# Layer-1 expert sums made channel-major with the weights held in TensorE, and a reordered start of attention

### Which function is being tuned?

```python
x = x + moe_gated(groupnorm(x))     # 1024 tokens x 256 channels, 8 experts, hidden 1024, top 2:
#   y_e = (silu(x @ w1_e) * (x @ w3_e)) @ w2_e ;  out = sum_e gate[:, e] * y_e
t = t + attention(layernorm(t))     # one causal sequence of 1024, 16 heads of 16
t = t + moe(layernorm(t))           # 8 experts, hidden 512, top 2, gelu
```

### What does the change do?

Five things change.

1. **Layer 1, experts 0 to 6.** `down_turned`: the weights stand still (two blocks of 128 channels) and 288 columns of activations move, 6 matmuls a chunk, channel-major sums in banks 4 and 5. After the expert ACT copies both sums to SBUF (`copied_sums`), PE turns them to token-major in bank 6 with 4 and then 2 transposes, within chunks 0 and 1 of the next expert (`turn_sums`), and ACT gates them from there (`gated_sums`) behind chunks 1 and 2. Expert 7 keeps the old form, with bank 7 for the last tile.
2. **Rows.** Gathers from the second expert on and all adds move 32 rows for a tile of 32.
3. **Ones.** The third operand's ones are two POOL memsets, right after layer 1.
4. **PE_ORDER** is another list: four projections first, six before the first `R`, 15 `R` (17 before) and 4 `v` (3) ahead of the first `C`, and 48 filler matmuls (28), of which 15 (0) stand ahead of the first `C`. Fillers ahead of it write bank 4 and wait for nothing.
5. Some semaphores are merged, and one memset of `got` is added at the start.

```diff
+        def down_turned(m, n, f, par, wait_lo):
+            first = m.ups * P
+            for k in range(KC):
+                at = slice(first + k * P, first + (k + 1) * P)
+                for i, w in enumerate((w_hi, w_lo)):
+                    pe.matmul(bank[4 + k][:, 0:n], w[:, f, at], a_hi[:, par, 0:n], start=f == 0 and i == 0, stop=False)
+            wait_lo()
+            for k in range(KC):
+                mm = pe.matmul(bank[4 + k][:, 0:n], w_hi[:, f, first + k * P:first + (k + 1) * P], a_lo[:, par, 0:n],
+                               start=False, stop=f == m.nf - 1)
+            return mm
+        def turn_sums(m, e, tiles):
+            for t, rows_n in tiles:
+                for k in range(KC):
+                    mm = pe.transpose(bank[6][0:rows_n, (t % 2) * C + k * P:(t % 2) * C + (k + 1) * P],
+                                      sums[:, k, t * P:t * P + rows_n], ident[:, :])
+            mm.then_inc(sums_turned, 1)
...
             def down(e, f):
-                if f == 0:
+                if e and turns(m, e - 1):
+                    if f == 0:
+                        pe.wait_ge(sums_copied, e)
+                        pe.wait_ge(s["gy_ready"], e)
+                        turn_sums(m, e - 1, m.tiles[0:2])
+                    elif f == 1:
+                        pe.wait_ge(sums_gated, e)
+                        turn_sums(m, e - 1, m.tiles[2:])
+                elif f == 0:
                     pe.wait_ge(s["gy_ready"], e + 1)
...
+            def copied_sums(e):
+                act.wait_ge(s["a_free"], (e + 2) * m.nf)
+                act.wait_ge(s["gates"], e + 1)
+                act.wait_ge(sums_turned, 2 * e)
+                for k in range(KC):
+                    ins = act.activation(sums[:, k, 0:m.nb], bank[4 + k][:, 0:m.nb], ACT.Copy)
+                ins.then_inc(sums_copied, 1)
...
                     if f == 0:
-                        if not first:
+                        if not first and turns(m, e - 1):
+                            copied_sums(e - 1)
+                        elif not first:
                             gated_outputs(e - 1, 1 - par)
                         split_hi(m, e, m.nf - 2)
                         split_hi(m, e, m.nf - 1)
                     elif f >= 2 and more:
                         split_hi(m, e + 1, f - 2)
+                    if f == 1 and not first and turns(m, e - 1):
+                        gated_sums(e - 1, 1 - par, m.tiles[0:2], sums_gated)
+                    elif f == 2 and not first and turns(m, e - 1):
+                        gated_sums(e - 1, 1 - par, m.tiles[2:], s["gy_ready"])
...
-                for t, _ in m.tiles_of(e):
-                    pool.indirect_dma_start(res_d, bass.IndirectOffsetOnAxis(to_row[:, par, t:t + 1], 0),
-                                            gated_y[:, par, t, :], None, compute_op=ALU.add
+                for t, n in m.tiles_of(e):
+                    pool.indirect_dma_start(res_d, bass.IndirectOffsetOnAxis(to_row[0:n, par, t:t + 1], 0),
+                                            gated_y[0:n, par, t, :], None, compute_op=ALU.add
...
         pool.wait_ge(moe_sems["l0"]["o_left"], 1)
+        for h in range(2):
+            half = k_st[P // 2 * h + P // 4:P // 2 * (h + 1), SCALAR_ONES].rearrange("p b t -> p (b t)")
+            link(pool.memset(half.bitcast(F32), 1.0))
...
-                if n == 2 * NH - 1:
-                    for g in range(EARLY_ONES, STACKS):
-                        ones_of_stack(g)
...
 PE_ORDER = (
-    "ppvpvpvpRRRRRRRRpRpRXRRRRRRRpCvvCRRCRCR3RCR2RCVRVXRCvCRRVRCRRCvCRVvCRVRCRRCVRCRCRVCXRCRVCRRCRVRC"
...
+    "ppppvpp2RRRR3RRRR3RpvX2RRR3R2RRpvvCRCR3R2RCR2RCRVRRCVRR2XCRCRCRVRRCRCvCvRCVvRCRRVRCRCRVCRRCVCRXC"
...
```

More of the change, by code:

```diff
@@ L125, in attention_order @@
         if kind.isdigit():
-            order.append(("keep", int(kind), summing, units_done))
+            order.append(("keep", int(kind), summing, units_done, done["C"] == 0))
             continue
@@ L295, in build, with sum_bank, turns @@
     max_rows = in_experts("max_rows", [P, 2, HALF], F32)
+    sums = got_o[:, :, :].rearrange("p t c -> p (t c)")[:, 0:KC * NB].rearrange("p (k t) -> p k t", k=KC)
+    def sum_bank(t, last):
+        return bank[7] if last and t == NT - 1 else bank[4 + t]
+    def turns(m, e):
+        return m.gated and e < E - 1
     def probs_of(u, step):
@@ L541, in _ @@
         pool.memset(hot_o[:, :, L0.nb:NB], 0.0)
+        link(pool.memset(got[:, :, NT - 1, :], 0.0))
         pool.memset(gated_y[:, :, NT - 1, :], 0.0).then_inc(made, 1)
@@ L766, in up_products, with down_products @@
             return mm
[L768 removed]
+        def down_products(m, tiles, f, par, wait_lo, last=False):
             n = m.ups * P
@@ L773, in down_products @@
                 for i in range(2):
-                    pe.matmul(bank[4 + t][0:rows_n, 0:C], a_hi[:, par, t * P:t * P + rows_n], w_parts[i],
+                    pe.matmul(sum_bank(t, last)[0:rows_n, 0:C], a_hi[:, par, t * P:t * P + rows_n], w_parts[i],
                               start=f == 0 and i == 0, stop=False)
@@ L1014, in _ @@
             elif kind == "keep":
-                n, summing, taken_before = piece[1:]
-                if not summing:
+                n, summing, taken_before, before_cols = piece[1:]
+                if not summing and not before_cols:
                     pe.wait_ge(proj_free, len(PROJS))
@@ L1021, in _ @@
                 for _ in range(n):
-                    pe.matmul(bank[7], zeros[:, :], places[:, 0:HALF], start=not summing, stop=not summing,
+                    pe.matmul(exp_bank[0] if before_cols else bank[7], zeros[:, :], places[:, 0:HALF], start=not summing, stop=not summing,
                               skip_group_check=True)
@@ L1147, in stage, with gated_sums @@
                                    ).then_inc(s["up_free"], 1)
+            def copied_sums(e):
[5 more added lines that the diff above has]
+                ins.then_inc(sums_copied, 1)
+            def gated_sums(e, par, tiles, done):
+                act.wait_ge(sums_turned, 2 * e + (1 if done is sums_gated else 2))
+                act.wait_ge(s["gy_free"], e + 1)
+                for t, rows_n in tiles:
+                    ins = act.activation(gated_y[0:rows_n, par, t, :], bank[6][0:rows_n, (t % 2) * C:(t % 2 + 1) * C],
+                                         ACT.Copy, scale=gate_of[0:rows_n, par, t:t + 1])
+                ins.then_inc(done, 1)
             def gated_outputs(e, par):
@@ L1204, in _ @@
         act.wait_ge(attn_in, 16 * (2 * KC + 2))
-        act.activation(wqkv_hi[:, :, :], wqkv[:, :, :], ACT.Copy).then_inc(wqkv_hi_done, 1)
+        act.activation(wqkv_hi[:, :, :], wqkv[:, :, :], ACT.Copy).then_inc(scalar_ready, 1)
         act.wait_ge(moe_sems["l0"]["o_left"], 1)
-        for g in range(EARLY_ONES):
+        for g in range(SCALAR_ONES):
             ones_of_stack(g)
```

59 lines of the change are left out of this document (35 added, 24 removed).

### What does the profiler show before the change?

One profiled execution on the slowest core, in us unless ns is written; L12 is line 12 of the kernel. 1 busy time (PEld: TensorE's weight loads), 2 busy tenths in 40 slices (PEclk: granted clock), 3 DMA queues, 4 the chain that ended last, 5 costly groups with the idle time before them and its releaser, 6 DMA issues.

```text
span 586.0 us, 10589 instructions
## 1 busy us (share of the span) xinstructions
PE 517.6 (88%) x3726; PEld 386.1 (66%) x3727; DVE 393.1 (67%) x998; ACT 286.7 (49%) x662; POOL 204.3 (35%) x243
## 2 busy tenths in 40 slices
PE   4777999999999997298889999998999799899992
PEld 2456999999999897075445454444345378798882
DVE  3658888788878773365767867767126758767651
ACT  2433444544445432642044567575763047475771
POOL 6052225053251230368050132202110255557745
PEclk9689999999999999595799999999999899799998
DMA  8955467465673520627360032000003355666854
GB/s 311 312 148 179 140 176 197 138 164 153 188 192 119 135 28 1 165 61 143 50 109 2 2 51 58 4 1 2 2 2 103 128 152 127 146 162 143 176 119 46
DMA packets 50185, 66.45 MB, mean 113 GB/s; under 512 B 6400, under 2 KB 37632, under 8 KB 50112
## 3 DMA queue, kind: packets, MB, share of 16 engines
q1 hardware_dynamic: 38320, 48.46, 27.1%
q0 software_dynamic: 11808, 17.25, 16.4%
HBM read 46.62 MB, written 13.70 MB: 103 GB/s over the span
## 4 chain that ended last, share of the span: by engine, by line
PE 69%; DVE 12%; DMA 7%; ACT 5%; issue 4%; POOL 2%; SPq 1%; POOLq 0%; ACTq 0%; DVEq 0%
PE banks L703 21%; PE banks L774 11%; PE banks L1040 6%; PE banks L1010 6%; PE banks L778 5%; PE banks L936 5%; PE banks L943 4%; DVE w_lo L1346 3%; PE banks L709 3%; PE banks L758 2%; DMA got<-rows,from_row 2%; ACT gated_y L1155 2%; DMA rows<-rows 2%; PE banks L1066 1%; ACT w_hi L1099 1%
## 5 line engine op out<-in xcount | busy, mean ns | idle before, releaser
L1235 ACT ACTIVATE probs<-banks 128x512 f32<-128x512 f32 (+3 forms) x192 | 83.7, 489 | 52.5 <-PE banks L1010 51.3
L1610 DVE TENSOR_REDUCE maxes<-banks 128x2 f32<-128x1024 f32 (+2 forms) x96 | 89.7, 956 | 25.7 <-PE banks L943 17.6
L1346 DVE TENSOR_TENSOR w_lo<-stage,w_hi 128x512 fp32r<-128x512 f32 (+1 forms) x200 | 90.8, 504 | 21.6 <-ACT w_hi L1099 20.8
L774 PE MATMUL banks<-w_hi,a_hi 128*128 128x256 f32 (+1 forms) x296 | 79.2, 296 | 7.7 <-DVE a_hi L1444 6.7
L1099 ACT ACTIVATE w_hi<-stage 128x512 fp32r<-128x512 f32 (+1 forms) x200 | 83.5, 483 | 2.3 <-DMA stage<-in_w 2.3
L648 POOL DMA_INDIRECT res<-gated_y,to_row x24 | 38.5, 1602 | 129.6 <-ACT gated_y L1155 106.0
L703 PE MATMUL banks<-xg_hi,w_hi 128*128 128x288 f32 (+2 forms) x328 | 77.9, 319 | 2.7 <-issue 1.6
L774 PE MATMUL banks<-w_lo,a_hi 128*128 128x256 f32 (+1 forms) x296 | 74.5, 281 | 0.0
L703 PE MATMUL banks<-xg_lo,w_hi 128*128 128x288 f32 (+2 forms) x328 | 73.2, 305 | 0.0
L703 PE MATMUL banks<-xg_hi,w_lo 128*128 128x288 f32 (+2 forms) x328 | 73.1, 304 | 0.0
L1138 ACT ACTIVATE sil<-banks 128x288 f32<-128x288 f32 x64 | 26.1, 408 | 75.8 <-PE banks L703 75.8
(11 more groups left out here) (194 smaller groups left out, 819.7 us busy)
## 6 DMA issues: line engine op xcount, KB each, us to landing
stage<-in_w SPq DMA_DIRECT2D x48, 512.0 KB, 5.5
stage<-in_ffn_w SPq DMA_DIRECT2D x36, 256.0 KB, 3.8
rows<-rows SPq DMA_DIRECT2D x2, 1056.0 KB, 6.0
rows<-rows SPq DMA_DIRECT2D x2, 1024.0 KB, 6.7
k_st<-qk_hi POOLq DMA_DIRECT2D x24, 64.0 KB, 3.7
q_st<-qk_hi SPq DMA_DIRECT2D x24, 64.0 KB, 3.3
xT<-in_xT SPq DMA_DIRECT2D x2, 512.0 KB, 4.0
tok<-res SPq DMA_DIRECT2D x2, 512.0 KB, 4.5
```

Source lines behind the costliest of these rows:

```text
L774: pe.matmul(bank[4 + t][0:rows_n, 0:C], a_hi[:, par, t * P:t * P + rows_n], w_parts[i], start=f == 0 and i == 0, stop=False)
L1235: act.activation(probs_of(u, step)[:, j, c0:HALF], exp_bank[n % EXP_BANKS][:, c0:HALF], ACT.Exp, scale=float(C) ** -0.5).then_inc(by_scala ...
L1346: ins = dve.tensor_tensor(lo, src, f32(hi), ALU.subtract)
L1610: dve.tensor_reduce(maxes[:, u % 2, 2 * pr:2 * pr + 2, i % QT, c], out[:, :].rearrange("p (h t) -> p h t", h=2)[:, :, 0:w], AX_X, ALU.max) ...
```

### What were the times without the change?

| | us |
|---|---|
| runs shown | 586.07, 594.36, 605.89 (median 594.36) |
| the profiled execution, whole | 587.57 |
| its span, first to last instruction | 586.0 |
| PE / DVE / ACT / POOL busy | 517.6 / 393.1 / 286.7 / 204.3 |
| layer 1's experts, chain of waits | about 36 to 231.4 |
| attention's matmuls, first projection to last piece | 254.3 to 447.0 |

### Did it help?

Faster: a run takes 4.8% less time than it did.

The changed kernel takes **563.12 us** (median of 4 runs, 561.56 to 565.74) against 594.31 (4 runs, 586.07 to 605.89). The ratio is 0.952, with a 95% interval from 0.942 to 0.963; it compares means and leaves out the run of 605.89, which fell in a slower state. Kernels that keep PE's former list have runs up to 24 us apart, those with the new list mostly within 5; the profiled execution of before (587.57) is one of its shorter ones, that of the changed kernel (563.45) an ordinary one.

What follows compares the result with a forecast made beforehand. PE was taken as the bound in layer 1 and mid-attention, the first `C`'s start as what counts at attention's start. From 587.57, 8.6 for layer 1 and 5.6 for attention came off: 573.4, so 573, range 563 to 586.

Steps and rivals of the forecast that it cites:

- better case: Attention: waits left later on are closed too, giving 565 us in total; chance 0.10.
- Layer 1, -8.6 forecast: Layer 1: 14.1 us saved, less 8.0 for transposes, plus 2.5 of waits given back, a gain of 8.6 us.
- The saving: Layer 1 `down`: six matmuls cost 0.80 instead of 1.06 us a chunk, 14.4 in seven experts, 14.1 after expert 0's wait.
- the price of the transposes: Layer 1: six transposes with stopping and starting cost PE 1.15 us an expert, 8.0 in seven.
- The waits given back: Layer 1: eight waits of `down` for `a_hi`, mostly at chunk 1 of each expert, close and return 2.5 us.
- The rival of dear transposes: Layer 1: transposes cost more than the row says, or DVE eats the gain; gain only 4 to 5, total 578; chance 0.11.
- DVE's slack: Layer 1: two `a_hi` lie 2.14 us apart against 2.39 of a chunk on PE, so DVE keeps up with 0.25 to spare.
- Late adds: Layer 1: later gating makes POOL's adds late for `to_row`, DVE stands in seven experts, total 594; chance 0.04.
- The last add, forecast 0: End of layer 1: the second add still moves 128 rows, landing about when the third did; 0, between 0 and -1.
- The first `C`, forecast 33 us behind the first projection: Attention's start: the first `C` comes after 33 us instead of 40.4, released by the maxima's DMA, 7.5 us earlier.
- the cold rival: Attention's start stays at half clock; attention gains 0.8 us instead of 5.6, total 578.2; chance 0.20.
- Behind the first `C`, forecast +1.85: Attention: two `R` and five fillers more and one `v` less behind the first `C` add 1.85 us.

Runs made afterwards that it cites:

- full-row experiment: The changed kernel with the gathered rows' third tile turned over all 128 rows of its buffer instead of 32; measured 563.53 us.
- maxima-first kernel: The changed kernel with the first unit's maxima copied ahead of the second group's twelve q copies and two `R` moved behind the second `C`; 564.07 us.
- no fillers behind: The changed kernel without 19 of the 33 filler matmuls behind the first `C`; measured 565.0 us (564.2 to 565.64).

### Why was the prediction right in kind and 10 us too high?

That 563.12 lies inside the range of 563 to 586, by 0.1 us, is luck: single runs of the changed kernel end on either side of 563. The prediction had a better case, 565 with a chance of 0.10, but for waits closed later in attention; of the 10 us missed, 2.4 lie in attention and 4.2 in layer 1. Its 0.62 for faster is not the sum named beside it, 0.375 + 0.10 + 0.06 = 0.54; the rest was put on the median as a base.

**Layer 1, -8.6 forecast, -12.8 measured.** The saving was right: six matmuls take 0.80, 14.4 us in seven experts. The step that failed is the price of the transposes: "three in 125.63 to 126.11, 0.48 us", 0.16 each, 8.0 in all. It measured 0.68 an expert, 4.8. The row was of the wrong shape: its third tile has 32 rows, and the change of rows is what costs there, while the sums' last tile has 32 columns out and stands on 128 rows as the others do. The trace of before had rows of the right shape, in layer 3:

```profile
491.11 0.49 PE L758 MATMUL banks<-ident,got 128*128 128x128 f32 x3
491.35 0.36 PE L774 MATMUL banks<-w_hi,a_hi 128*128 128x256 f32 x1
```

Three take 0.24 there; by that the six would have been 0.5 and 0.2 for stop and start, 4.9 in seven experts. The waits given back were 6.7 - 3.8 = 2.9 where 2.5 stood. Together 14.4 - 4.8 + 2.9 = 12.5 of the 12.8.

The rival of dear transposes was further off still. The Trainium skill's page "TensorE: Matmul & The Clock Gate", section "Part 4: PE-mode transpose", has about 275 ns for one in a kernel; the trace agrees for the length of one and not for what it costs in a row of them:

```profile
L819 PE MATMUL banks<-ident,got_o x42: 271/272/273, 66.7 to 201.7; 128*128 128x128 f32 x28, 128*32 128x128 f32 x14
```

Each is 272 ns long, and the next starts 0.09 us behind it.

**DVE's slack.** It was priced right for this change (no new wait at 88% busy), and the full-row experiment found its end: another 0.46 us taken off PE brings 0.14.

**Late adds, forecast as 594 with 0.04.** Did not happen. An add's issue took up to 2.10 us, as before, and `to_row` stood at 130.83 right behind other work of DVE, without a wait.

**The last add, forecast 0, measured -1.2.** The step that "the second of its three still moves 128 rows and lands about when the third did" was wrong: the third add's issue begins 2.40 us behind the second's (224.18 - 221.78), so even the short third one lands last, and its own landing counts. Over all profiles the gain is nearer 0.8.

**The first `C`, forecast 33 us behind the first projection, by SP's queue; measured 32.9, by SP's queue.** The mechanism holds, and the maxima-first kernel bears it out. That the time holds to 0.1 us is luck in part: SP's q copies end 29.1 us behind the first projection where 28.7 was forecast, and the first `C` comes 1.25 us behind the maxima's issue (272.14 - 270.89) where 1.68 was. That the start stays warm was the condition. Without the fillers, or with the ones on ACT, it does not, and the first `C` is at 36.9 or 37.7: the cold rival was real, and both parts were needed to avoid it.

**Behind the first `C`, forecast +1.85, measured -0.5.** The work that was added is there. What failed is "while PE never stops there, another order alone gives nothing": PE did stop. Before it is busy 144.83 of 148.6 us behind the first `C`, after 146.10 of 148.1. PE does 1.3 us more and idles 1.8 less. One wait of the former list, gone in the new one, alone is longer than that:

```profile
410.70 0.59 PE L1022 MATMUL banks<-places,zeros 128*128 128x512 f16 x2 [2.26 <-ACT taken L1242]
```

The sum of the misses against 573.4: 4.2 in layer 1, 2.4 in attention, 1.2 at the last add, 2.2 of noise at the two ends and before the projections.

**What none of the tries beat.** Maxima first, no fillers behind and full rows all end within 2 us of the change. In layer 1 DVE is next to PE, in attention the work that is moved out of the start comes back behind the first `C`. The merged semaphores and the added memset were not tried alone.

### What carries over to other kernels?

Price an operation by a row of the same shape, from start to start, and look through all stages for one: a row of the same stage, but with 32 rows in the third tile, made the term two thirds too high. Moving the start of a stage earlier is worth only what the engine behind it can keep; compare the last piece, not the first. In a stretch that waits for others, matmuls on zeros can be worth more than their time, and the price of leaving them out shows in the granted clock over the whole stretch behind.

### What did the hardware show that was not expected?

- A transposition whose input has 32 rows, behind one with 128, holds the weight load 0.17 us idle; with 128 rows in all three the group takes 0.25 instead of 0.48.
- Half clock can last while PE is busy throughout: in one execution with the former list PE was busy 35.00 of 35 us behind the first `C` at a granted clock of 0.50, and the stretch to the last piece took 167.7 us instead of 148.
- The last indirect add of layer 1 landed in 2.81 us with 32 rows (2.73 to 3.47 over nine profiles); with 128 it took 3.87, and 4.04 in the chain of before. Its issue takes 1.33 us; with 128 rows none took under 1.546.
